# Attention scores of two heads per step as six 64-row matmuls, in a two-layer graph kernel

**Profiler page.** How to read it: one execution, slowest core, us unless ns; L and a number is a source line. 1 busy time by engine, 2 the same in 40 slices (tenths; PEclk the granted TensorE clock), 3 DMA queues, 4 the chain that set the end, 5 groups by cost and what they waited for, 6 DMA issues and landing times.

```text
span 3363.7 us, 58922 instructions
## 1 busy us (share of the span) xinstructions
PE 3319.5 (99%) x18448; PEld 2800.0 (83%) x18448; DVE 2712.3 (81%) x5586; ACT 2107.8 (63%) x4369; POOL 560.8 (17%) x455
## 2 busy tenths in 40 slices
PE   7999999999999999999999999999999999999998
PEld 6788888888888888888888888888888888888886
DVE  7878888778887788887788877888778888778875
ACT  5766666666666666666666666666666666666663
POOL 0111111111211111111111111121111111111111
PEclk9999999999999999999999999999999999999999
DMA  4111122111121111211111211112111121111110
GB/s 132 36 55 55 34 59 62 44 50 44 50 62 44 56 44 43 62 52 53 52 38 56 62 44 50 47 47 62 44 56 48 39 62 53 53 50 41 52 51 26
DMA packets 78299, 173.91 MB, mean 52 GB/s; under 512 B 9920, under 2 KB 9920, under 8 KB 78272
## 3 DMA queue, kind: packets, MB, share of 16 engines
q1 hardware_dynamic: 78272, 173.58, 17.6%
HBM read 72.88 MB, written 33.55 MB: 32 GB/s over the span
## 4 chain that ended last, share of the span: by engine, by line
PE 96%; DVE 2%; issue 1%; ACT 0%; DMA 0%; POOL 0%; SPq 0%; POOLq 0%; DVEq 0%; ACTq 0%
PE group_bank L269 52%; PE score_bank L325 14%; PE o_bank L353 14%; PE turn_bank L336 13%; PE group_bank L313 2%; PE o_bank L361 2%; DVE score_bank L595 0%; PE turn_bank L269 0%; DVE H L644 0%; DVE PT L600 0%; DVE KS L572 0%; DVE osum L608 0%; DVE QS L572 0%; DVE hn L639 0%; DVE acc L639 0%
## 5 line engine op out<-in xcount | busy, mean ns | idle before, releaser
L460 ACT ACTIVATE probs<-score_bank,nmin 128x512 f32<-128x512 f32 x1024 | 704.9, 688 | 787.5 <-DVE nmin L595 716.1
L595 DVE CUSTOM_DVE_ANT_0 score_bank<-score_bank,mask 128x512 f32<-128x512 f32 x1024 | 713.8, 697 | 386.1 <-PE score_bank L325 373.5
L353 PE MATMUL o_bank<-PT,VS 128*128 128x512 f32 x2048 | 726.2, 436 | 0.2
L600 DVE TENSOR_TENSOR PT<-turn_bank,PT 128x512 fp32r<-128x512 f32 x1024 | 702.2, 686 | 8.6 <-ACT PT L467 8.6
L467 ACT CAST PT<-turn_bank 128x512 fp32r<-128x512 f32 x1024 | 599.6, 586 | 127.9 <-PE turn_bank L336 109.1
L325 PE MATMUL score_bank<-KS,QS 128*128 128x512 f32 x2048 | 653.7, 401 | 5.5 <-DVE QS L572 5.1
L336 PE MATMUL turn_bank<-ident,probs 128*128 128x128 f32 x4096 | 613.9, 272 | 6.0 <-DVE PT L600 4.3
L336 PEld LDWEIGHTS turn_bank<-ident,probs 128*128 128x128 f32 x4096 | 496.9, 140 | 115.2 <-DVE PT L600 11.1
L325 PEld LDWEIGHTS score_bank<-KS,QS 128*128 128x128 f32 x2048 | 375.5, 189 | 83.6 <-DVE QS L572 6.0
L269 PEld LDWEIGHTS group_bank<-WV,hT 128*128 128x128 f32 x3072 | 396.9, 189 | 25.3
L792 POOL TENSOR_TENSOR acc<-acc,osum 128x512 f32<-128x512 f32 x128 | 166.0, 1297 | 1508.0 <-DVE osum L617 1503.6
(11 more groups left out here) (69 smaller groups left out, 3160.8 us busy)
## 6 DMA issues: line engine op xcount, KB each, us to landing
KS<-KS SPq DMA_DIRECT2D x256, 256.0 KB, 3.7
acc<-in_x_dram SPq DMA_DIRECT2D x128, 256.0 KB, 2.7
out_dram<-res SPq DMA_DIRECT2D x128, 256.0 KB, 2.0
hn<-in_x_dram SPq DMA_DIRECT2D x31, 1024.0 KB, 5.3
hn<-in_x_dram SPq DMA_DIRECT2D x4, 256.0 KB, 3.1
probs<-in_L_gnn_Wk_dram SPq DMA_DIRECT2D x1, 1024.0 KB, 7.5
probs<-in_L_gnn_Wq_dram SPq DMA_DIRECT2D x1, 1024.0 KB, 10.1
mask<-in_adj_dram SPq DMA_DIRECT2D x1, 1024.0 KB, 11.1
```

What stands on the lines that cost most here:

```text
L353: mm = nc.tensor.matmul(o_bank[h % 2][:], VS[:, j, h].rearrange("p s d -> p (s d)"), PT[:, j, s], start=(j == 0 and s == HI), stop=(j == T ...
L460: nc.scalar.activation(probs[:, h % 2, i], score_bank[i % 2][:], ACT.Exp, scale=-1.0, bias=nmin[:, h, i:i + 1], accum_out=sums[:, h, i:i + ...
L595: nc.vector.tensor_tensor_reduce(score_bank[i % 2][:], score_bank[i % 2][:], mask[:, i], 1.0, 3.4e38, ALU.add, ALU.min, nmin[:, h, i:i + 1 ...
L600: nc.vector.tensor_tensor(PT[:, j, LO], turn_bank[j % 2][:], PT[:, j, HI].bitcast(F32), ALU.subtract).then_inc(pt_done, 1)
```

**Timings so far.**

| | before |
|---|---|
| median of 3 runs (lowest to highest) | 3365.12 us (3364.73 to 3366.37) |
| span of the profiled execution | 3363.7 us |
| TensorE matmul busy | 3319.5 us (99%) |
| TensorE weight load busy | 2800.0 us (83%) |
| VectorE busy | 2712.3 us (81%) |
| ScalarE busy | 2107.8 us (63%) |
| GpSimd busy | 560.8 us (17%) |
| DMA over the span | mean 52 GB/s |

**Task.**

```python
# layer 0
h = jnp.maximum(_layernorm(x, axis=-1), 0.0)
q = (h @ Wq + bq).reshape(b, n, 8, 64); k = ...; v = ...
scores = jnp.einsum('bihd,bjhd->bhij', q, k) / jnp.sqrt(64.)
scores = scores + jnp.where(adj == 0, -1e9, 0.0)[None, None]
weights = jax.nn.softmax(scores, axis=-1)
x = x + jnp.einsum('bhij,bjhd->bihd', weights, v).reshape(b, n, 512)
# layer 1
h = jnp.maximum(_layernorm(x, axis=-1), 0.0)
norm_adj = adj * deg_inv_sqrt[:, None] * deg_inv_sqrt[None, :]
x = x + jnp.einsum('nm,bmo->bno', norm_adj, jnp.einsum('bni,io->bno', h, weight)) + bias
```

**Change tried.**

- A step now covers one score tile of the even head of a pair and one of the odd head, two tiles behind. It is done in every second quarter, four steps ahead. Each tile gets three matmuls of 64 rows, the even head on partitions 0 to 63 and the odd head on 64 to 127, in turns; each head has its own score bank. Before, two tiles took four matmuls of 128 rows.
- K is no longer doubled, and its 256 DMAs are gone. K and Q are split by one instruction of 128 partitions on ScalarE and one on VectorE, in place of two of 64 partitions on each.
- VectorE masks, and ScalarE exponentiates, both tiles of a step in the same quarter. `probs` has 12 tiles in place of 8.
- The list of pieces is reordered: K and Q of the second pair and the groups L 2 and L 3 move to other places, two of them into the next batch, so the first two batches are outside the loop. GpSimd's bias sum goes by row tiles at one place.

```diff
 ORDER = (
-    ("K", 1, 0), ("Q", 1, 0), ("K", 2, 0), ("V", 2, 0), ("Q", 2, 0), ("V", 3, 0), ("K", 3, 0), ("Q", 3, 0),
-    ("G", 0, -1), ("G", 1, -1), ("G", 2, -1), ("X", 0, 1), ("G", 3, -1), ("X", 1, 1), ("L", 0, -1), ("X", 2, 1),
-    ("L", 1, -1), ("X", 3, 1), ("K", 0, 1), ("Q", 0, 1), ("L", 2, -1), ("L", 3, -1), ("V", 0, 1), ("V", 1, 1),
+    ("L", 2, -2), ("L", 3, -2), ("K", 2, 0), ("Q", 2, 0), ("V", 2, 0), ("V", 3, 0), ("K", 3, 0), ("Q", 3, 0),
+    ("G", 0, -1), ("G", 1, -1), ("X", 0, 1), ("G", 2, -1), ("X", 1, 1), ("X", 2, 1), ("G", 3, -1), ("X", 3, 1),
+    ("K", 0, 1), ("Q", 0, 1), ("L", 0, -1), ("V", 0, 1), ("K", 1, 1), ("Q", 1, 1), ("V", 1, 1), ("L", 1, -1),
 )
...
+AHEAD = TB
+def step_tiles(step):
+    even = [(step // TB, 0, step % TB)]
+    odd = [((step - 2) // TB, 1, (step - 2) % TB)] if step > 1 else []
+    return even + odd
+def quarter_tiles(n, last):
+    return [(p, e, i) for p, e, i in step_tiles(n // 2 + AHEAD) if not (last and p >= PAIRS)]
...
-            def double_k(b, p):
-
-                sp.wait_ge(done["K"], 4 * b + p + 1)
-                sp.dma_start(KS[HD:P, p % 2, 0].bitcast(F32), KS[0:HD, p % 2, 0].bitcast(F32)).then_inc(k_doubled[p % 2], 16)
-                sp.dma_start(KS[0:HD, p % 2, 1].bitcast(F32), KS[HD:P, p % 2, 1].bitcast(F32)).then_inc(k_doubled[p % 2], 16)
...
-            def scores(b, h, i):
-
-                g, pair = GB * b + TB * h + i, h // 2
-                if i == 0 and h % 2 == 0:
-                    pe.wait_ge(done["Q"], PAIRS * b + pair + 1)
-                    pe.wait_ge(k_doubled[pair % 2], 32 * (PAIRS // 2 * b + pair // 2 + 1))
-                need(pe, exp_done, g - 1)
-                for s in (HI, LO):
-                    mm = nc.tensor.matmul(score_bank[i % 2][:], QS[:, pair % 2, h % 2, P * i:P * i + P],
-                                          KS[:, pair % 2, h % 2, s], start=(s == HI), stop=(s == LO))
-                mm.then_inc(scores_ready, 1)
+            def scores(b, tiles):
+                for p, e, i in tiles:
+                    if i == 0 and e == 0:
+                        pe.wait_ge(done["K"], PAIRS * b + p + 1)
+                        pe.wait_ge(done["Q"], PAIRS * b + p + 1)
+                    need(pe, exp_done[e], TB * (PAIRS * b + p) + i)
+                for l, r in TERMS:
+                    for p, e, i in tiles:
+                        rows = slice(HD * e, HD * e + HD)
+                        mm = nc.tensor.matmul(score_bank[e][:], QS[rows, p % 2, l, P * i:P * i + P],
+                                              KS[rows, p % 2, r], start=((l, r) == TERMS[0]), stop=((l, r) == TERMS[-1]))
+                        if (l, r) == TERMS[-1]:
+                            mm.then_inc(scores_ready[e], 1)
...
                 for h in range(HEADS):
                     for q in range(TB):
-                        if h + 1 < HEADS:
-                            scores(b, h + 1, q)
-                        elif not last:
-                            scores(b + 1, 0, q)
+                        if q % 2 == 0:
+                            scores(b, quarter_tiles(TB * h + q, last))
                         for part in todo[h][q]:
                             piece(*part, b)
...
-                    for e in range(2):
-                        rows = slice(HD * e, HD * e + HD)
-                        to = KS[rows, i % 2, e, HI] if kind == "K" else QS[rows, i % 2, e]
-                        cols = bk_cols if kind == "K" else bq_cols
-                        last = nc.scalar.activation(to, psum[rows, :], ACT.Identity, bias=cols[rows, i:i + 1])
+                    to, cols = (KS, bk_cols) if kind == "K" else (QS, bq_cols)
+                    last = nc.scalar.activation(to[:, i % 2, HI], psum[:], ACT.Identity, bias=cols[:, i:i + 1])
...
-            def mask_scores(b, h, i):
+            def mask_scores(b, p, e, i):
...
-                        if h + 1 < HEADS:
-                            mask_scores(b, h + 1, q)
-                        elif not last:
-                            mask_scores(b + 1, 0, q)
+                        for tile in quarter_tiles(TB * h + q, last) if q % 2 == 0 else ():
+                            mask_scores(b, *tile)
```

More of the change, by code:

```diff
@@ L41 @@
 ORDER = (
[3 rows of a table removed]
-)
-PARTS = (3, 3, 2, 3, 2, 3, 2, 3, 2, 2, 2, 3, 3, 3, 3, 2,
-         3, 3, 2, 3, 2, 3, 2, 3, 3, 3, 3, 3, 3, 3, 2, 2)
[3 rows of a table added]
+)
+PARTS = (2, 3, 2, 3, 2, 3, 2, 3, 2, 3, 2, 3, 2, 3, 3, 3,
+         3, 3, 3, 3, 2, 3, 2, 3, 2, 3, 2, 3, 2, 3, 3, 3)
 X1_STATS = ((1, 1), (1, 1), (1, 1), (1, 2))
@@ L56, with slot, quarters @@
 X_STATS = ((0, 0), (0, 0), (0, 0), (0, 3))
-X_APPLY = ((3, 1), (3, 2), (3, 3), (3, 3))
+X_APPLY = ((3, 0), (3, 1), (3, 2), (3, 2))
 BEFORE = tuple(zip([("X", c, 0) for c in range(CB)] + [("K", 0, 0), ("Q", 0, 0)]
[L60 to L63, removed]
+                   + [("A", m, 0) for m in range(TB)] + [("K", 1, 0), ("Q", 1, 0), ("V", 0, 0), ("V", 1, 0)],
+                   (0, 1, 2, 3, 0, 1, 2, 3, 2, 3, 0, 1, 0, 1)))
+AFTER = tuple(zip([("L", 2, -2), ("L", 3, -2)] + [("G", i, -1) for i in range(CB)]
+                  + [("L", n, -1) for n in range(TB)], (0, 1, 2, 3, 0, 1, 2, 3, 0, 1)))
+AFTER_HAD = ((0, ("L", 0, -2)), (1, ("L", 1, -2)))
+AHEAD = TB
[5 more added lines that the diff above has]
+    return [(p, e, i) for p, e, i in step_tiles(n // 2 + AHEAD) if not (last and p >= PAIRS)]
+def slot(p, e, i):
+    return 6 * e + (2 * (p % 2) + i if i < 2 else 2 + i)
 def parts(group):
     return (None,) if group[0] in "XA" else tuple(range(4))
-def quarters(first, last):
-    run = [("V", 0, 0), ("V", 1, 0)]
+def quarters(first, second, last):
+    run = [("V", 0, 0), ("V", 1, 0)] if first else [("Q", 1, 0), ("V", 1, 0)] if second else [("V", 1, 0), ("L", 1, -2)]
     flat = []
     for g in ORDER:
-        there = not (first and g[2] < 0) and not (last and g[2] > 0)
+        there = not (first and g[2] < 0) and not (second and g[2] < -1) and not (last and g[2] > 0)
         flat += [(g, len(run) % 2, run[-2], c, c == parts(g)[-1]) if there else None for c in parts(g)]
@@ L131, in gnn_layers @@
         QS = sb("QS", [P, 2, 2, TOK], F32R)
-        KS = sb("KS", [P, 2, 2, 2, TOK], F32R)
+        KS = sb("KS", [P, 2, 2, TOK], F32R)
         VS = sb("VS", [P, TB, HEADS, 2, HD], F32R)
-        probs = sb("probs", [P, 2, TB, TOK])
+        probs = sb("probs", [P, 12, TOK])
         PT = sb("PT", [P, TB, 2, TOK], F32R)
@@ L157, in gnn_layers @@
         wk_loaded, wq_loaded, wv_loaded, w1_loaded = (sem(f"w{n}_loaded") for n in "kqv1")
-        k_doubled = [sem(f"k_doubled{i}") for i in range(2)]
         res_free = sem("res_free")
@@ L179, in gnn_layers @@
         h1_hi, h1_done = sem("h1_hi"), sem("h1_done")
-        scores_ready, masked, exp_done = sem("scores_ready"), sem("masked"), sem("exp_done")
+        scores_ready = [sem(f"scores_ready{e}") for e in range(2)]
+        masked = [sem(f"masked{e}") for e in range(2)]
+        exp_done = [sem(f"exp_done{e}") for e in range(2)]
         turned, pt_hi, pt_done, pv_done = sem("turned"), sem("pt_hi"), sem("pt_done"), sem("pv_done")
@@ L209, in _ @@
                 sp.dma_start(hn[:, t], x_rows[0, :, t]).then_inc(x0_loaded[t], 16)
-            sp.dma_start(probs[:, 0], wk.rearrange("(c p) n -> p c n", p=P)).then_inc(wk_loaded, 16)
-            sp.dma_start(probs[:, 1], wq.rearrange("(c p) n -> p c n", p=P)).then_inc(wq_loaded, 16)
+            sp.dma_start(probs[:, 0:TB], wk.rearrange("(c p) n -> p c n", p=P)).then_inc(wk_loaded, 16)
+            sp.dma_start(probs[:, TB:2 * TB], wq.rearrange("(c p) n -> p c n", p=P)).then_inc(wq_loaded, 16)
             sp.dma_start(bk_cols[:], bk.rearrange("(c p) -> p c", p=P), allow_slow_non_contiguous=True).then_inc(cols_loaded, 16)
@@ L230, in load_acc, with store, batch @@
                     sp.dma_start(acc[:, t], x_rows[b, :, t]).then_inc(acc_loaded, 16)
-            def store(b):
-                for n in range(TB):
+            def store(b, first, second):
+                for n in (first, second):
                     sp.wait_ge(done["L"], 4 * b + n + 1)
                     sp.dma_start(out_rows[b, :, n], res[:, n]).then_inc(res_free, 16)
-            def batch(b, first=False, last=False):
+            def batch(b, first=False, second=False, last=False):
                 if not last:
@@ L242, in batch @@
                     sp.dma_start(hn[:], x_rows[b + 1]).then_inc(x_loaded, 16)
-                double_k(b, 1)
-                double_k(b, 2)
+                if not first and not second:
+                    store(b - 2, 2, 3)
                 if not first:
                     load_acc(b)
[L247 to L253, removed]
+                    store(b - 1, 0, 1)
             sp.wait_ge(w_split, 3)
@@ L256, in _ @@
             batch(0, first=True)
-            with sp.Fori(1, BATCH - 1) as b:
+            batch(1, second=True)
+            with sp.Fori(2, BATCH - 1) as b:
                 batch(b)
```

(152 more changed lines are left out.)

**Estimate beforehand.** TensorE was taken to bound the kernel: 3365 us, less 118 us for overlapping halves, plus 25 us for waits and switches, gave 3272 us, range 3240 to 3420 us. Chances were faster 0.66, within 0.2% 0.05, slower 0.29.

**Outcome.** The edit cost 4.7% of the run time.

| | before | after |
|---|---|---|
| median (lowest to highest, 4 runs each) | 3365.74 us (3364.73 to 3367.59) | 3524.82 us (3524.21 to 3525.63) |
| ratio to before, 95% interval | | 1.0473 (1.0458 to 1.0488) |
| span of the profiled execution | 3363.7 us | 3523.8 us |
| TensorE weight load busy | 2800.0 us (83%) | 2644.1 us (75%) |
| VectorE busy | 2712.3 us (81%) | 2542.1 us (72%) |

The kernel became 159 us slower, although VectorE lost 170 us of work, ScalarE lost 212 us and the DMAs of K are gone. The mean granted TensorE clock was the same (0.997 before, 0.995 after), so it explains none of this.

A forecast was written before the change was run, and what follows sets the result against it.

The forecast's parts named there:

- TensorE sets the end.: Whole kernel: TensorE bounds it, the chain that ended last being 96% TensorE; other engines matter only if TensorE waits.
- The two halves of the array run at the same time, so two tiles take three rounds of 0.23 us.: Score matmuls: six 64-row matmuls in three rounds of 0.23 us make a step 0.69 us, against 0.92 us.
- the 118 us of the forecast: Score matmuls on TensorE's path: 512 steps each lose 0.23 us if the halves overlap, 118 us less.
- A small loss at each switch, with some waits 25 us in all.: TensorE: switches between full-array and half-array matmuls, with a few waits, give back 25 us.
- The strongest way to the other side: Score steps: array empties at two switches a step, 0.18 us each; 184 us against 118 gained, about 3430 us.
- The rest of TensorE's work only changes places: TensorE's work other than the scores: it only moves, with no time of its own gained or lost.
- The worry: One quarter now holds two masks of 697 ns and two exponents of 688 ns; few waits expected.

**Why the prediction was wrong.**

The forecast was 3272 us, and 3524.8 us were measured: 159 us slower where 93 us faster was said. The main cause is that every change between 128-row and 64-row matmuls costs TensorE about 0.20 us, and no weights are loaded ahead across it. With two changes in each of 512 steps this costs some 200 us, more than the 118 us that the overlap of the two halves saves. Two new waits for a PSUM bank in each batch add 76 us.

- **TensorE sets the end.** Right. The chain is 94% TensorE after the change, and VectorE's 170 us and ScalarE's 212 us of saved work, with K's DMAs, bought nothing. With the scores as four full-array matmuls (which sum both heads and leave one term out) and the two new waits for a PSUM bank taken away by moved quarter boundaries, but all of this kept, the kernel took 3370.7 us, 5 us more than the original.
- **The two halves of the array run at the same time, so two tiles take three rounds of 0.23 us.** Right. The two matmuls of a round start 0.003 to 0.004 us apart, and the third round starts 0.23 us after the second. Six half-array matmuls take 0.89 us including a part of the cost of the switches, where one after the other at 0.23 us each they would take 1.38 us. By these starts the term is worth the 118 us of the forecast; no run has the pairs without the switches, so it wasn't timed alone. The Trainium skill, "TensorE: Matmul & The Clock Gate", Part 3, says that small matmuls in different tiles of the array run concurrently; this trace agrees by the 0.89 us.
- **A small loss at each switch, with some waits 25 us in all.** This step failed, and by its size turned the sign. The 25 us rested on no row of the trace. The switch costs about 0.20 us, or 200 us in 1024 switches. Before the change, the weights of the next matmul were loaded 0.23 to 0.24 us ahead of it. After it, the first load behind a change of shape starts only together with its matmul, and the two matmuls with V ahead of the scores take 0.64 us to the next start in place of 0.55. With four full-array matmuls in place of the six, in the same order, the kernel took 3442.4 us, 82 us less than the changed one: that is the net of about 200 us for switches less 118 us for the overlap. With two more switches for each pair of tiles and the same matmuls it took 3744.6 us, 220 us more, of which about 208 us are 1000 switches at 0.21 us. The Trainium skill, "TensorEngine Tiling (Array Packing)", Key Properties, says that changing the tiling mode drains TensorE; the runs fit this, with 0.20 us a time, but no trace shows the array drain.
- **The strongest way to the other side, an array that empties at each switch, was priced at 0.18 us a switch and 3430 us.** That each switch costs time was right, and the price nearly so (0.20 us). But the 0.18 us rested on no row, so that it came near is luck. A slower kernel was given a chance of 0.29, the range ended at 3420 us, below this way's own 3430 us, and neither held anything for a second loss beside it.
- **"The rest of TensorE's work only changes places", with few waits.** This step failed too. The worry was the wrong one: two masks and two exponents in one quarter delay TensorE hardly at all (5.6 us of waits for an exponent, 2 times). Instead, after two of the four groups of the product G (second layer), the new list and quarters put only one short transpose of X before the next piece that needs the bank of the group, while ScalarE and VectorE still split it (0.59 + 0.70 us, covered by 0.35 us). Before the change, an end of a quarter with 1.36 us of other work stood there too. Without it there are two waits of about 1 us in each batch, 61 us idle and 76 us with what surrounds them. With only two boundaries of the quarters moved, and the 64-row scores kept, the kernel took 3448.5 us, 76 us less, and these waits were gone. The list of pieces was in the diff and their quarters are in the kernel, so that the distance between the last matmul of a group and the next use of its bank could have been counted.

The balance of these parts, of which the 118 us are worked out from starts and the others timed: 3365.7 - 118 (overlap) + 200 (switches) + 76 (waits) + 5 (rest) = 3529 us, against 3524.8 us measured. What the last 5 us are made of stays open. It is also not shown what the engine does within the 0.20 us; the traces show only that no load is brought ahead, and that the last matmul before a change and the first behind it each take about 0.10 us more to the next start.

**What to carry to other kernels.**

Half-array matmuls of two heads do run side by side, but each change of shape has a price, here 0.20 us, nearly as much as one matmul of 512 columns (0.23 us). Count switches against rounds saved: one round saved for two switches loses, and by these numbers (an estimate; no run tried it) the same pairs gain only where one visit saves clearly more than 0.40 us, which needs longer runs of one shape and PSUM banks to hold them. When the order of pieces or their division into quarters changes, count for each group what stands between its last matmul and the next use of its bank, and hold that against the time of its eviction.

**What was new about the hardware.**

- A change between 128-row and 64-row matmuls costs 0.20 us in either direction. From 128 to 64 rows, the last matmul with V takes 0.33 us to the next start in place of 0.23, and the first round behind it 0.33 in place of 0.23. From 64 to 128 rows, the last round takes 0.32 us and the first matmul behind it 0.34, again in place of 0.23 (medians of the trace). With four switches for a pair of tiles, three group matmuls between two of them take 0.90 instead of 0.70 us, and a single round of 64-row matmuls 0.42 us instead of 0.23.
- A weight load isn't brought forward over such a change. The first loads of the 512 visits to 64 rows account for 168 us of idle time of the weight loader with nothing to release it, 0.33 us each on average: 0.37 us behind matmuls with V, and 0.17 us behind four transposes.
- With two switches for every pair of tiles the matmuls' busy share still reads 97% (99% before) and the granted clock 0.995 (0.997 before), so neither number tells of this loss. The distance between starts, and the idle time of the weight loads, do.
